# Turning a mixed 256x256 weight matrix: TensorE transposes against 32x32 blocks on VectorE and sixteen transfers

**Profile.** The page is one execution under the profiler, slowest core; times in us unless marked ns, Lnnn a source line. Parts: engine busy times, 40 slices in busy tenths (PEclk is TensorE's granted clock), DMA queues, the critical chain, the costliest instruction groups (busy, mean ns, idle before and its releaser), DMA issues.

```text
span 498.0 us, 6449 instructions
## 1 busy us (share of the span) xinstructions
PE 492.1 (99%) x2176; PEld 405.6 (81%) x2176; DVE 354.0 (71%) x570; ACT 175.3 (35%) x273; POOL 2.1 (0%) x8
## 2 busy tenths in 40 slices
PE   8999999999999999999999999999999999999997
PEld 6778887888888888888888888888888888888885
DVE  4788998568676878675768678765866764666664
ACT  6745232325342333234443323332434122333330
POOL 0010000000000000000000000000000000000000
PEclk9899999999999999999999999999999999999999
DMA  8823422221313102311323110313222200130001
GB/s 285 369 70 122 133 80 84 100 92 63 128 63 105 43 0 68 122 63 64 126 70 120 42 42 12 114 63 126 63 80 109 79 28 0 64 123 4 0 1 42
DMA packets 10097, 41.94 MB, mean 84 GB/s; under 512 B 1888, under 2 KB 1888, under 8 KB 10080
## 3 DMA queue, kind: packets, MB, share of 16 engines
q1 hardware_dynamic: 8208, 37.79, 21.3%
q10 hardware_dynamic: 1872, 3.94, 2.2%
HBM read 39.62 MB, written 2.10 MB: 84 GB/s over the span
## 4 chain that ended last, share of the span: by engine, by line
PE 94%; DVE 3%; DMA 1%; issue 1%; SPq 0%; ACT 0%; DVEq 0%
PE act_ps L209 9%; PE lin_ps L209 9%; PE act_ps L207 9%; PE lin_ps L207 9%; PE act_ps L208 9%; PE lin_ps L208 9%; PE out_ps L209 8%; PE out_ps L208 8%; PE out_ps L207 8%; DMA const_sb<-consts_dram 1%; PE aux_ps L207 1%; PE aux_ps L209 1%; PE aux_ps L208 1%; PE aux_ps L352 1%; PE aux_ps L361 1%; PE aux_ps L363 1%
## 5 line engine op out<-in xcount | busy, mean ns | idle before, releaser
L437 ACT ACTIVATE act_out<-act_ps 128x512 f32<-128x512 f32 x96 | 57.4, 598 | 254.7 <-PE act_ps L209 247.3
L501 DVE SCALAR_TENSOR_TENSOR hid_f<-act_out,cur_mix,lin_ps 128x512 f32<-128x512 f32 x64 | 47.9, 748 | 73.1 <-PE lin_ps L209 73.1
L514 DVE TENSOR_TENSOR hid_l<-hid_f,hid_h 128x512 fp32r<-128x512 f32 x112 | 77.6, 693 | 3.9
L412 DVE TENSOR_TENSOR ring_l<-raw,ring_h 128x768 fp32r<-128x768 f32 x80 | 76.1, 952 | 0.1
L406 ACT ACTIVATE ring_h<-raw 128x768 fp32r<-128x768 f32 x80 | 66.9, 839 | 0.0
L512 DVE CAST hid_h<-hid_f 128x512 fp32r<-128x512 f32 x112 | 47.9, 427 | 5.0 <-DVE hid_f L498 0.7
L207 PE MATMUL act_ps<-x_h,ring_h 128*128 128x512 f32 x128 | 50.7, 396 | 0.0
L209 PE MATMUL act_ps<-x_l,ring_h 128*128 128x512 f32 x128 | 49.9, 390 | 0.0
L207 PE MATMUL lin_ps<-x_h,ring_h 128*128 128x512 f32 x128 | 49.9, 390 | 0.0
L209 PE MATMUL out_ps<-hid_l,ring_h 128*128 128x512 f32 x128 | 49.8, 389 | 0.0
L209 PE MATMUL lin_ps<-x_l,ring_h 128*128 128x512 f32 x128 | 49.8, 389 | 0.0
(11 more groups left out here) (180 smaller groups left out, 807.1 us busy)
## 6 DMA issues: line engine op xcount, KB each, us to landing
raw<-w_dram SPq DMA_DIRECT2D x44, 768.0 KB, 4.3
out_dram<-out_sb ACTq DMA_DIRECT2D x8, 256.0 KB, 2.0
w_raw<-w_dram SPq DMA_DIRECT2D x3, 512.0 KB, 6.7
x_f<-x_dram ACTq DMA_DIRECT2D x3, 512.0 KB, 3.9
w_raw<-w_dram SPq DMA_DIRECT2D x2, 256.0 KB, 5.7
const_sb<-consts_dram SPq DMA_DIRECT2D x2, 256.0 KB, 7.4
x_f<-x_dram SPq DMA_DIRECT2D x1, 512.0 KB, 8.3
out_sb<-consts_dram ACTq DMA_DIRECT2D x1, 256.0 KB, 2.8
```

Of the source, the lines that this page charges most:

```text
L412: eng.tensor_tensor(l, src, h.bitcast(F32), ALU.subtract).then_inc(weight_split, 1)
L437: nc.scalar.activation(act_out[:, par, :], act_ps[par][:, :], ACT.Gelu_apprx_tanh).then_inc(act_done, 1)
L501: ins = nc.vector.scalar_tensor_tensor(out=hid_f[:, par, :], in0=act_out[:, par, :], scalar=cur_mix[:, e:e + 1], in1=lin_ps[par][:, :], op ...
L514: nc.vector.tensor_tensor(hid_l[:, buf, :], hid_f[:, par, :], hid_h[:, buf, :].bitcast(F32), ALU.subtract).then_inc(hid_split, 1)
```

**Old kernel.**

| what | value |
|---|---|
| median of 3 runs | 499.15 us (498.92 to 500.74) |
| the profiled execution's own time | 500.33 us |
| its span in the trace | 498.0 us |
| busy: TensorE / VectorE / ScalarE | 492.1 / 354.0 / 175.3 us (99 / 71 / 35%) |
| TensorE's granted clock over the span | 0.995 of full speed |
| chain that ended last | TensorE 94%, VectorE 3%, transfers 1% |
| TensorE's wait for the mix ahead of its transposes | 0.3 us in total, once |
| VectorE busy in 38.3 to 73.0, and in 77.5 to 85.6 | 31.97 of 34.7 us, and 5.79 of 8.1 us |

**Task.**

```python
x = x + L0(x, cond):  w_bot = einsum('bg,got->bot', y, weight * mask);  einsum('bnt,bot->bno', x, w_bot) + bias
x = x + L1(x, cond):  x @ W_base + b_base + SCALING * lora(x, As, Bs, w)
x = x + L2(x, cond):  silu(x @ W_up[e] + b_up[e]) * (x @ W_gate[e] + b_gate[e]) @ W_down[e] + b_down[e]
x = x + L3(x, cond):  sum over 2 of 8 experts + shared:  (gelu(x @ gate) * (x @ up)) @ down
```

**Patch.** For the batches after the first, the mixed weights are no longer transposed by TensorE and stored by ScalarE. After the mix's last step VectorE transposes w0_sum within each 32x32 block into a new tile, w0_blocks. The sync engine waits for that and issues sixteen transfers, SBUF to SBUF, each of which carries the blocks of one block row and column of all four 128x128 quarters (32 partitions, four runs of 32 floats each) to their places in w0_t. They stand in its queue behind the sixth expert chunk and ahead of the loads of layer 2. The merged products wait for all sixteen. The first batch keeps its transposes on TensorE.

```diff
+        w0_blocks = sb("w0_blocks", [P, KD, D])
...
         def merged_products(pe, b, m, ps, w1, first=True):
-            pe.wait_ge(w0_t_stored, KD * b + m + 1)
+            if isinstance(b, int) and b == 0:
+                pe.wait_ge(w0_t_stored, m + 1)
+            elif m == 0:
+                pe.wait_ge(blocks_moved, 16 * BLOCKS * BLOCKS * b)
...
-        def store_w0_t(act, b, m, ps):
-            act.wait_ge(w0_turned, KD * b + m + 1)
-            nc.scalar.activation(w0_t[:, m, :, :], ps[:, m * D:(m + 1) * D], ACT.Copy).then_inc(w0_t_stored, 1)
...
+        def turn_blocks(dve, b):
+            dve.wait_ge(w0_step, w0_no(b, W0_STEPS))
+            nc.vector.transpose(w0_blocks.rearrange("p m o -> p (m o)"), w0_sum.rearrange("p m o -> p (m o)"))\
+                .then_inc(blocks_turned, 1)
...
+            def move_blocks(b):
+                sp.wait_ge(blocks_turned, b + 1)
+                for i in range(BLOCKS):
+                    for c in range(BLOCKS):
+                        src = w0_blocks.rearrange("p m (k o) -> p (m k) o", o=P)
+                        dst = w0_t.rearrange("p m k o -> p (m k) o")
+                        sp.dma_start(dst[c * BLOCK:(c + 1) * BLOCK, :, i * BLOCK:(i + 1) * BLOCK],
+                                     src[i * BLOCK:(i + 1) * BLOCK, :, c * BLOCK:(c + 1) * BLOCK])\
+                            .then_inc(blocks_moved, 16)
...
                         if (e, c) == L2_AFTER and not last:
+                            move_blocks(b)
                             load_layer2(LEAD, b, j, b + 1)
...
-                        if s == AT_TURN:
-                            for m in range(KD):
-                                turn_w0(pe, m, aux_ps[0], w0_no(b + 1, W0_STEPS))
...
-                        if s == AT_TURN + 1:
-                            act.wait_ge(w0_turned, KD * (b + 2))
-                            for m in range(KD):
-                                store_w0_t(act, b + 1, m, aux_ps[0])
...
                         if s in W0_AT:
                             w0_steps(dve, b + 1, W0_AT[s])
+                            if s == max(W0_AT):
+                                turn_blocks(dve, b + 1)
```

More of the change, by code:

```diff
@@ L63 @@
 AT_L2_END = STREAM.index(("layer2", U2 - 1)) + LAG + 1
+BLOCK = 32
+BLOCKS = P // BLOCK
 C_A, C_B, C_AT = 0, D, 2 * D
@@ L165, in build @@
         w0_turned, w0_t_stored = sem("w0_turned"), sem("w0_t_stored")
+        blocks_turned, blocks_moved = sem("blocks_turned"), sem("blocks_moved")
         bias_summed, front_bias_done = sem("bias_summed"), sem("front_bias_done")
```

**Effect.** Run time went up by 2.9%.

The changed kernel takes 514.81 us (median of 4 executions, 511.78 to 515.1) against 499.21 us of the kernel before on the same chip: a ratio of 1.0291, with a 95% interval of 1.026 to 1.0322. It is slower by 15.6 us, or 2.9%. The profiled execution took 515.1 us, with a span of 513.1 us (before: 498.0).

The account below looks back on a forecast made before the run. The prediction took TensorE to bound the kernel, busy 492 of 498 us. Waits losing 3.0 us against 1.85 us gained from removed transposes made it 1.2 us longer: 500.3 us, range 498.0 to 505.0.

Parts of the forecast that it names:

- TensorE bounds the kernel, and work that leaves its queue is gained: TensorE, busy 492 of 498 us: removing four transposes of mixed L0 weights in each of three passes gains 1.85 us together.
- The added work costs nothing where nobody waits for it: VectorE idles soon after the first pass's turn, and the layer 2 loads bear the delay: VectorE and sync queues: the turn costs nothing more, and layer 2's reload behind the transfers is early enough to be delayed.
- The turn on VectorE takes 0.6 us: After the mix on VectorE: one turn of 128x512, estimated at 0.6 us from the mix step's 0.69.
- Issues start 0.47 us apart, so the last starts 7.05 us after the first: Sync queue: sixteen issues back to back, 0.47 us apart, put the last start 15 x 0.47 = 7.05 us after the first.
- strongest way to slower: Sync queue: 128 rows of 128 bytes hold it 0.6 us per transfer; every pass waits 2 us longer, 506.2 us in all.
- Its other case: Sync queue: if issues take 0.38 us, the later passes do not wait and the kernel takes 498.6 us.
- The last transfer lands 2.3 us after its issue: End of the sixteen transfers: landing takes 2.3 us, as for the smallest transfer, 128 short rows, in the profile before.
- TensorE waits 2.2, 0.4 and 0.4 us: Ahead of the merged products in three passes: blocks land 10.05 us after the mix, so TensorE stands still 3.0 us together.
- A wait costs its own length: TensorE's queue in the three passes: any wait put into it is time lost, counted at its duration, 3.0 us together.

**Why the prediction was wrong.**

The prediction was 500.3 us with a range of 498.0 to 505.0 and 0.59 for no change; 514.81 us was measured. The kernel before takes 499.21 us. The main cause: TensorE, which bounds the kernel, stands still for 11.2 us in three waits for the turned blocks, because sixteen issues on one queue take 10.4 to 11.4 us, and behind each wait comes a stretch at half clock, 7.0 us more in all. Both numbers come from the trace. With eight of the sixteen transfers left out the waits vanish and the kernel takes 497.32 us; with the merged products two slots later it takes 499.46 us.

- *TensorE bounds the kernel, and work that leaves its queue is gained.* Right. It was counted as 1.85 us. With the merged products two slots later both with the blocks and with TensorE's transposes, the version with blocks is 1.9 us shorter behind the first mix; with eight of the sixteen transfers the trace is 1.9 us shorter there than that of the kernel before.
- *The added work costs nothing where nobody waits for it: VectorE idles soon after the first pass's turn, and the layer 2 loads bear the delay.* Right. With the turn and all transfers added beside the old path, the kernel took 499.24 us against 500.36.
- *The turn on VectorE takes 0.6 us.* It took 0.71 us: a small miss.
- *Issues start 0.47 us apart, so the last starts 7.05 us after the first.* This is the step that failed first, a term that was mis-sized. They start 0.64 us apart, and in the first pass one took 1.24: the last started 10.8 us after the first (76.16 to 87.00), and 9.8 in the second (200.89 to 210.72). The 0.47 came from loads at the kernel's start, which are another kind of transfer; what makes an issue of this kind longer stays open. The prediction named 0.6 us as its strongest way to slower, with the reason that each transfer carries 128 short rows. The number was close; the reason was wrong, for with a quarter of the rows an issue still took 0.59 us. (Its other case, issues 0.38 us apart, comes to 498.2 us by the prediction's own terms and not to 498.6.)
- *The last transfer lands 2.3 us after its issue.* It took less: 1.93 us in the first pass (87.00 to 88.93), 1.81 and 1.83 in the others. The 2.3 us belonged to a load at the kernel's start, which was not the smallest transfer, as the prediction had it: loads of 5.0 and 2.0 KB landed in 3.4 and 3.7 us in the same trace. The Trainium skill, page "DMA: Bandwidth & Descriptors", section "Anatomy of one DMA — SWDGE (gpsimd) path", puts a fixed cost of about 2.0 us on a transfer issued by GpSimd, whatever its size. The traces, with transfers issued by the sync engine, agree that a small transfer's time hardly depends on its size: a quarter of the bytes changed 1.8 us to 1.7.
- *TensorE waits 2.2, 0.4 and 0.4 us.* The arrival of TensorE was forecast well: in the second pass 9.7 us after the mix ended, and it was 9.6. The blocks came 12.4 us after it and not 10.05, in the first pass 13.5. So the waits were 5.6, 2.8 and 2.8 us. TensorE had no slack left in any pass, so the 2.4 us (3.5 in the first pass) by which the blocks came later than forecast went into the time undiminished. The issues made them 2.8 us later (3.8 in the first pass), and the quicker landing gave back 0.5 (0.4).
- *A wait costs its own length.* This is the step that was missing, and it is 7.0 us, beside waits that were 8.2 us longer than forecast. The clock fell during or just after each wait, and the 18.10 us from the merged products to their application became 20.01, 21.29 and 20.01. The strongest case to slower, 506.2 us, left it out too; with the 7.0 us it would have come to 513.2. With TensorE fed useless matmuls during the wait, the clock was 1.00 at all three places and the stretch was 18.36 us in each pass, which gives 6.2 us back. The Trainium skill, page "TensorE: Matmul & The Clock Gate", section "What's actually happening", says that the gate has two levels, 1.2 and 2.4 GHz, and follows how busy the array has been. The traces agree: 0.50 behind 5.6 us of idling, 1.00 with the useless matmuls in the wait.

**What to carry to other kernels.**

Moving work off the bounding engine is worth its duration only if the way round is shorter than the slack up to the consumer: here 2 us of transposes went, and a chain of 12.4 to 13.5 us came into a slot of 8.0 (first pass) to 9.6 us. Count many small transfers by issue time times their number, and take that time from issues of the same kind; making them smaller does not help, making them fewer or letting the consumer come later does. A wait of the engine that carries the kernel costs more than its length if its clock falls in it or just after it, so leave more slack there than the durations alone ask for.

**What the runs showed of the hardware.**

- An issue on the sync queue took 0.60 us for a transfer from tile to tile on 32 partitions, with four runs of 128 bytes per partition or with one (0.59), and such a transfer landed 1.8 us (1.7 with one run) after the start of its issue. A weight chunk of 768 KB was issued in 0.33 us in the same trace.
- The granted clock fell to 0.50 during the wait of 5.6 us and, in the second pass, near the end of a wait of 2.8 us; in the third pass it stayed at 1.00 through a wait of 2.8 us and fell 0.7 us after work had resumed. It was whole again 3.4, 6.1 and 4.1 us after work resumed. With 2.8 us of useless matmuls in front and 2.2 us of idling behind them it stayed at 1.00. In the changed kernel the slow stretch cost 1.9 us in the first and third pass and 3.2 us in the second, although the waits of the second and third are equal (2.8 us).
- VectorE's turn of 128x512 within 32x32 blocks took 0.71 us, near the 0.69 of a two-input operation of that size.
